# Row statistics and attention gates inside the node update, normalisation and first products in one chunked stage

## The diff under test

The row statistics of the norm are taken in the update, after every seventh tile. The gates lose their own stage: their loads are issued at the start of the update, their VectorE passes follow tiles 16, 24 and 32, their transposes tiles 20 and 28. The loops of VectorE and TensorE over the tiles are written out. One stage then applies the norm chunk by chunk, multiplies, and stores x by chunks. The attention vectors are folded into the weight, so that the eight extra columns come out of the same product.

```diff
-def hgt_update(nc, k):
+def hgt_update(nc, k, norm):
     with ExitStack() as ctx:
         sb = lambda n, s, d=fp32: ctx.enter_context(nc.sbuf_tensor("hu_" + n, s, d))
...
         p_turn, p_out = ps("turn", [P, 2, 512]), ps("out", [P, 2, 512])
         s_x, s_w, s_ch, s_skip, s_sig = (sem(n) for n in ("x", "w", "ch", "skip", "sig"))
         s_sums, s_types, s_turn, s_xT, s_out, s_added = (sem(n) for n in ("sums", "types", "turn", "xT", "out", "added"))
+        gates = gat_gates(nc, k, ctx)
         block = ctx.enter_context(nc.Block())
         @block.sync
...
             sp.dma_start(w[:], k.L0_Wa.rearrange("t (h i) o -> i (t h) o", i=P)).then_inc(s_w, 16)
             sp.dma_start(bias[:], k.L0_ba).then_inc(s_w, 16)
             sp.dma_start(k.x_now[:], k.x.rearrange("(t p) d -> p t d", p=P)).then_inc(s_x, 16)
+            gates.sp_load()
             def load(u, g, turn):
                 if after(u, 2):
...
                 sp.dma_start(types_in[:, g, :], k.node_type[ds(u * P, P)].partition_broadcast(P)).then_inc(s_type[g], 16)
             grouped(sp, T, load)
+            gates.sp_store()
         @block.vector
         def _(dve):
             v = nc.vector
             link = chained(dve, s_ch)
+            norm.dve_begin()
             link(v.tensor_scalar(per[:], k.acc[:, :, D], 1.0, None, ALU.max))
             v.reciprocal(per[:], per[:]).then_inc(s_per, 1)
...
                 o = k.x_now[:, ds(u, 1), :].squeeze(1)
                 v.scalar_tensor_tensor(o, p_out[:, g, 0:D], share[:, ds(u, 1)], o, ALU.mult, ALU.add).then_inc(s_added, 1)
-            grouped(dve, T, tile, last=1)
+            for u in range(T):
+                tile(u, u % 2, u // 2)
+                if (u + 1) % CH == 0:
+                    dve.wait_ge(s_added, u + 1)
+                    norm.dve_stats(u // CH)
+                if u == T // 3:
+                    gates.dve_near(link)
+                if u == T // 2:
+                    gates.dve_low()
+                if u == 2 * T // 3:
+                    gates.dve_last()
         @block.scalar
         def _(act):
...
                     mm(p_out[:, g, 0:D], xT[:, g, c, :], w[:, c, :], start=(c == 0), stop=False)
                 mm(p_out[:, g, 0:D], maskT[:, g, :], bias[:], start=False, stop=True).then_inc(s_out, 1)
-            grouped(pe, T, tile, last=3)
+            for u in range(T):
+                tile(u, u % 2, u // 2)
+                if u == T // 3 + 4:
+                    gates.pe_least()
+                if u == T // 2 + 4:
+                    gates.pe_last()
...
-def node_products(nc, k, name, x, weight, cols, table, bias=None, attention=None, keep=None):
...
-def norm_rows(nc, k, name, x, eps, other=None, scale=None, store=None):
...
-def gat_gates(nc, k):
...
+def gat_gates(nc, k, ctx):
+    sb = lambda n, s, d=fp32: ctx.enter_context(nc.sbuf_tensor("gt_" + n, s, d))
+    sem = lambda n: k.semaphore("gt_" + n)
+    near = sb("near", [P, 3, BLOCKS, P])
+    least = sb("least", [P, 2, BLOCKS])
+    low = sb("low", [BLOCKS, 2 * CARRY + 1])
+    ps = ctx.enter_context(nc.psum_tensor("gt_ps", [P, 2, 512], fp32))
+    p_least = ctx.enter_context(nc.psum_tensor("gt_ps_least", [P, 2, 512], fp32))
+    s_in, s_low, s_turned, s_least, s_last, s_out, s_kept = (
+        sem(n) for n in ("in", "low_s", "turned", "least_s", "last", "out", "kept"))
+    def sp_load():
+        for q, first in enumerate((1, 0, 2)):
+            rows = k.place_ext[first:first + S * P].rearrange("(b s e) -> s b e", s=BS, e=P)
+            for h in range(GHEADS):
+                nc.sync.dma_start(near[h * BS:(h + 1) * BS, q, :, :], rows).then_inc(s_in, 16)
+    def sp_store():
+        nc.sync.wait_ge(s_low, 1)
+        nc.sync.dma_start(k.tot_dram, low[:]).then_inc(s_out, 16)
+        nc.sync.wait_ge(s_out, 16)
+    def dve_near(link):
+        v = nc.vector
+        v.memset(low[:], -BIG)
+        v.tensor_copy(k.src_at[:], k.src_step[:])
+        v.tensor_scalar(k.alone[:], k.acc[:, :, D], 0.0, None, ALU.is_equal)
+        v.wait_ge(s_in, 16 * 3 * GHEADS)
+        for way in (1, 0):
+            same = near[:, 1 + way, :, :]
+            link(v.tensor_tensor(same, near[:, 0, :, :], same, ALU.is_equal))
+            link(v.tensor_scalar(k.gate[:, way, :, :], same, -1.0, BIG, ALU.add, ALU.mult))
+            link(v.tensor_reduce(least[:, way, :], k.gate[:, way, :, :], AX.X, ALU.min))
+        link(v.tensor_copy(near[:, 0, 0, 0:1], near[:, 0, 0, 0:1]))
+        v.tensor_copy(near[:, 0, 0, 1:2], near[:, 0, 0, 1:2]).then_inc(s_least, 1)
+    def dve_low():
+        v = nc.vector
+        v.wait_ge(s_turned, 1)
+        of = lambda a: a.rearrange("b (h s) -> b h s", h=GHEADS)
+        v.tensor_copy(of(low[:, 0:CARRY])[:, :, 1:BS], of(p_least[0:BLOCKS, 0, 0:P])[:, :, 0:BS - 1])
+        v.tensor_copy(of(low[:, CARRY:2 * CARRY])[:, :, 0:BS - 1], of(p_least[0:BLOCKS, 1, 0:P])[:, :, 1:BS])
+        v.tensor_copy(low[:, 2 * CARRY:2 * CARRY + 1], p_least[0:BLOCKS, 0, BS - 1:BS]).then_inc(s_low, 1)
+    def dve_last():
+        v = nc.vector
+        v.wait_ge(s_last, 1)
+        for half in range(2):
+            n = BLOCKS // 2
+            ins = v.tensor_scalar(k.not_last[:, half * n * BS:(half + 1) * n * BS], ps[:, half, 0:n * BS], -BIG, None, ALU.mult)
+        ins.then_inc(s_kept, 1)
+    def pe_least():
+        nc.tensor.wait_ge(s_least, 1)
+        for way in range(2):
+            ins = nc.tensor.transpose(p_least[0:BLOCKS, way, 0:P], least[:, way, :], k.ident[:])
+        ins.then_inc(s_turned, 1)
+    def pe_last():
+        for b in range(BLOCKS):
+            half, n = b // (BLOCKS // 2), b % (BLOCKS // 2)
+            ins = nc.tensor.transpose(ps[:, half, n * BS:(n + 1) * BS], near[0:BS, 2, b, :], k.ident[0:BS, 0:BS])
+        ins.then_inc(s_last, 1)
...
+def first_products(nc, k, norm):
+    x = k.x_now[:]
     with ExitStack() as ctx:
+        s_keep = k.semaphore("gp0_keep")
+        product = row_products(nc, k, ctx, "gp0", x, [(k.L1_W0, 0)], D, k.h_table, (k.L1_a_src0, k.L1_a_dst0))
         block = ctx.enter_context(nc.Block())
         @block.sync
         def _(sp):
+            product.sp_load()
+            kept = k.x_dram.rearrange("(t p) d -> p t d", p=P)
+            for c in range(CHUNKS):
+                t = slice(c * CH, (c + 1) * CH)
+                sp.wait_ge(norm.s_done, c + 1)
+                sp.dma_start(kept[:, t, :], x[:, t, :]).then_inc(s_keep, 16)
+                for u in range(c * CH, (c + 1) * CH):
+                    product.sp_store(u)
+            product.sp_end()
+            sp.wait_ge(s_keep, 16 * CHUNKS)
+        @block.vector
+        def _(dve):
+            norm.dve_apply(0)
+            product.dve_fold()
+            for c in range(1, CHUNKS):
+                norm.dve_apply(c)
+        @block.tensor
+        def _(pe):
+            pe.wait_ge(norm.s_done, 1)
+            product.pe_turn(0)
+            for u in range(T):
+                if u + 1 < T:
+                    pe.wait_ge(norm.s_done, (u + 1) // CH + 1)
+                    product.pe_turn(u + 1)
+                product.pe_multiply(u)
         @block.scalar
         def _(act):
+            norm.act_root(0)
+            for u in range(T):
+                c, i = u // CH, u % CH
+                if i == 0 and c + 1 < CHUNKS:
+                    norm.act_root(c + 1)
+                if u == 0:
+                    product.act_turned(0)
+                if u + 1 < T:
+                    product.act_turned(u + 1)
+                product.act_keep(u)
...
         k.recycle()
         with ExitStack() as first:
             k.x_now = first.enter_context(nc.sbuf_tensor("x_first", [P, T, D], fp32))
-            hgt_update(nc, k)
-            norm_rows(nc, k, "n0", k.x_now[:], 1e-5)
-            node_products(nc, k, "gp0", k.x_now[:], [(k.L1_W0, 0)], D, k.h_table, attention=(k.L1_a_src0, k.L1_a_dst0), keep=k.x_dram)
+            norm = row_norm(nc, k, first, "n0", k.x_now[:], 1e-5)
+            hgt_update(nc, k, norm)
+            first_products(nc, k, norm)
         if upto < 4: return
 -        gat_gates(nc, k)
         gat_pass(nc, k, "ga0")
         k.recycle()
         gat_tail(nc, k, "gu0", k.L1_b0, False, [(k.L1_W1, 0)], D, k.h_table, (k.L1_a_src1, k.L1_a_dst1))
```

More of the change, by code:

```diff
@@ L1546, in tile @@
                 mm(p_out[:, g, 0:D], maskT[:, g, :], bias[:], start=False, stop=True).then_inc(s_out, 1)
-            grouped(pe, T, tile, last=3)
-def node_products(nc, k, name, x, weight, cols, table, bias=None, attention=None, keep=None):
[L1555 to L1558, removed]
-    with ExitStack() as ctx:
[L1560 to L1576, removed]
@@ new lines, in _ @@
+            for u in range(T):
[60 more added lines that the diff above has]
+        ins.then_inc(s_last, 1)
+    class part:
+        pass
+    r = part()
+    r.sp_load, r.sp_store, r.dve_near, r.dve_low, r.dve_last, r.pe_least, r.pe_last = (
+        sp_load, sp_store, dve_near, dve_low, dve_last, pe_least, pe_last)
+    return r
```

(137 more changed lines are left out.)

## The computation

```python
x = layernorm(x + L0(x, ...))            # L0 ends: trans = typed_linear(t, node_type, Wa, ba)
                                         #          a = sigmoid(skip)[node_type]; trans * a + x * (1 - a)
def _gat_conv(x, src, dst, W, a_src, a_dst, b):
    h = (x @ W).reshape(N, HEADS, HID)               # 4 heads of 64
    e_src = einsum('nhd,hd->nh', h, a_src)
    e_dst = einsum('nhd,hd->nh', h, a_dst)
    e = leaky_relu(e_src[src] + e_dst[dst], 0.2)
    ex = exp(e - segment_max(e, dst)[dst])           # softmax over the edges of a destination
    ...
```

## Where the time went without the edit

| what | value |
|---|---|
| median of 3 runs | 8937.27 us (8931.68 to 8975.78) |
| the profiled execution, and its span | 8929.03 us, 8927.2 us |
| busy: TensorE, VectorE, ScalarE, GpSimd | 74%, 57%, 39%, 59% of the span |
| span 3265 to 3488 (update): TensorE busy, VectorE busy | 219.28 us, 111.57 us of 223; granted clock 0.99 |
| span 3488 to 3595 (norm, first products): the same | 25.50 us, 79.46 us of 107; granted clock 0.63 |
| span 3595 to 3690 (products, gate loads): the same | 42.22 us, 53.77 us of 95; granted clock 0.86 |
| first passes of the gates, VectorE, each twice | 3.63, 1.89 and 3.62 us |
| transposes of the gates on TensorE (26) | 3.0 us busy |
| x loaded in the update | issued at 3228.86 us, VectorE waits for it until 3252.45 us |
| later norm with the statistics instruction: aggregation, 49 tiles | 4.0 us busy |

### One profiled run, no edit

One profiled execution on the slowest core, in us unless ns is written; L12 is line 12 of the kernel. 1 busy time (PEld: TensorE's weight loads), 2 busy tenths in 40 slices (PEclk: granted clock), 3 DMA queues, 4 the chain that ended last, 5 costly groups with the idle time before them and its releaser, 6 DMA issues. The chain is left out here.

```text
span 8927.2 us, 118301 instructions
## 1 busy us (share of the span) xinstructions
PE 6565.5 (74%) x26625; PEld 4174.1 (47%) x26625; DVE 5114.0 (57%) x11362; ACT 3478.5 (39%) x8516; POOL 5250.7 (59%) x5176
## 2 busy tenths in 40 slices
PE   1799976888888876477776677774788888855554
PEld 0355543444444445355554555553666663433333
DVE  6322227888888865566666666667555554133334
ACT  0111112333333321355554555552566663333333
POOL 0677746666666610277774577771577770177775
PEclk6899988999999988777777777777899999977777
DMA  0333325555555521455553555553444443333332
GB/s 13 99 121 121 126 106 180 154 148 153 153 152 151 153 79 41 113 151 149 155 151 105 164 150 150 154 152 95 121 130 130 130 121 128 139 104 104 104 104 76
DMA packets 619006, 1123.79 MB, mean 126 GB/s; under 512 B 248839, under 2 KB 365008, under 8 KB 606048
## 3 DMA queue, kind: packets, MB, share of 16 engines
q0 software_dynamic: 251328, 663.04, 26.2%
q1 hardware_dynamic: 353151, 446.27, 15.9%
q10 hardware_dynamic: 14112, 9.64, 0.4%
HBM read 922.45 MB, written 196.02 MB: 125 GB/s over the span
## 5 line engine op out<-in xcount | busy, mean ns | idle before, releaser
L1910 POOL DMA_INDIRECT ga_got<-h_table,src_at x1664 | 1706.2, 1025 | 1188.8 <-POOLq L1785 536.2
L1333 POOL DMA_INDIRECT ag_got<-kr_table,pair_step x832 | 792.6, 953 | 656.6 <-SPq L1310 403.3
L2047 PE MATMUL ga_ps_sum<-ga_got,ga_hot 128*128 128x264 f32 x3328 | 1134.9, 491 | 59.1 <-DVE ga_got L2122 30.8
L970 POOL DMA_INDIRECT hp_got<-kv_table,pair_step x832 | 813.7, 978 | 518.7 <-PE hp_ps_u L1111 209.4
L2659 POOL DMA_INDIRECT ml_got<-p_table,ml_at x832 | 792.9, 953 | 479.0 <-issue 251.5
L1365 PE MATMUL ag_sum<-ag_got,ag_hot 128*128 128x256 f32 x1664 | 597.2, 522 | 461.6 <-DMA ag_got<-kr_table,pair_step 459.4
L483 POOL DMA_INDIRECT sorted_rows<-step_w x782 | 749.4, 958 | 238.8 <-issue 238.8
L2047 PEld LDWEIGHTS ga_ps_sum<-ga_got,ga_hot 128*128 128x128 f32 x3328 | 734.0, 239 | 279.6 <-issue 88.1
L2141 DVE TENSOR_TENSOR acc<-acc,ga_ps_sum 128x264 f32 x1664 | 706.0, 424 | 263.3 <-PE ga_ps_sum L2047 145.0
L1401 DVE TENSOR_TENSOR acc<-acc,ag_sum 128x256 f32 x832 | 350.7, 422 | 690.2 <-PE ag_sum L1365 646.0
L1365 PEld LDWEIGHTS ag_sum<-ag_got,ag_hot 128*128 128x128 f32 x1664 | 411.4, 259 | 647.6 <-issue 401.7
(11 more groups left out here) (444 smaller groups left out, 12034.4 us busy)
## 6 DMA issues: line engine op xcount, KB each, us to landing
ga_place<-place_ext SPq DMA_DIRECT2D x416, 256.0 KB, 4.1
kv_table<-acc SPq DMA_DIRECT2D x49, 2048.0 KB, 7.3
hp_place<-place_ext SPq DMA_DIRECT2D x208, 256.0 KB, 3.5
kr_table<-rp_p_out SPq DMA_DIRECT2D x49, 1024.0 KB, 3.8
ga_got<-h_table,src_at POOLq DMA_INDIRECT x1664, 2.8
ml_attr<-in_edge_attr SPq DMA_DIRECT2D x832, 32.0 KB
hp_got<-kv_table,pair_step POOLq DMA_INDIRECT x832, 3.7
ml_got<-p_table,ml_at POOLq DMA_INDIRECT x832
```

Source lines behind the costliest of these rows:

```text
L970: pool.indirect_dma_start(got[:, slot(g) + q, 0:2 * D], None, k.kv_table, bass.IndirectOffsetOnAxis(ap=k.pair_step[:, s:s + 1], axis=0))\
L1333: pool.indirect_dma_start(got[:, kk % WAYS, q, 0:table_row], None, table, bass.IndirectOffsetOnAxis(ap=numbers[:, s:s + 1], axis=0)).then_ ...
L1910: pool.indirect_dma_start(got[:, slot(g) + q, :], None, k.h_table, bass.IndirectOffsetOnAxis(ap=k.src_at[:, s:s + 1], axis=0))\
L2047: mm(p_sum[:, q, 0:HROW], hot[:, g % 4, q, :], got[:, slot(g) + q, :], start=True, stop=True)\
```

## Forecast, written ahead of the run

Serial stages behind the update, mostly DVE normalisation, products and gates, were taken as removable; TensorE sets the update's end at 4.45 us a tile. 233 - 81 - 48 = 104 us saved; 8937 - 104 = 8833 us, range 8800 to 8865.

## Measured

The edit saved 1.4% of the run time.

The changed kernel takes 8814.21 us (median of 4 runs, 8806.13 to 8838.86) against 8936.39 us (8931.68 to 8975.78): a ratio of 0.9858, 95% interval 0.9824 to 0.9893, about 122 us less. The forecast was 8833 us in a range of 8800 to 8865. The profiled execution took 8806.13 us, with a span of 8804.0 us.

A forecast was written before the change was run, and what follows sets the result against it.

The forecast's parts named there:

- All that stands behind the update, 233 us: Between node update and first attention pass: four serial stages, about 233 us, all removed and replaced by one stage.
- The new product stage takes 81 us: Stage replacing those behind the update: products at 1.39 us a tile, about 10 us ahead, 2 to 3 behind; 81 us.
- The gate block: In the update: gate passes hold DVE some 19.6 us at one tile, only 2 of them slack; costs 17.6 us.
- The statistics cost 10 us in the update: In the update: seven blocks of 3 us against 2 us of slack, the last fully exposed; 10 us.
- The node types wait behind the gate loads, 17 us: Start of the update: twelve gate loads issued ahead of node types, 30 us transfer following x; first tile about 17 us later.
- 28 small transposes cost 3.5 us: On TensorE, added to the update: 28 small transposes cost 3.5 us.
- The rival: Product stage stalls at seven chunked x stores, 80 us; update's remaining tiles at lower clock, 142 us; 9055 us; slower: chance 0.02.
- 48 were forecast: Added to the update by gate passes, statistics, transposes and late node types: together 48 us.
- the 104 us forecast: Whole saving: 233 us removed, less 81 for the new stage and 48 added to the update.

## Afterwards

### Why the prediction was right

The time is inside the range and 19 us below the forecast. The main cause of the 122 us gained is that the norm and the first products are no longer two stages in a row, the one paced by VectorE and the other by VectorE and the stores of its rows: 100.4 us come from these two. VectorE's busy time for them falls from 132.5 to 41.2 us, and most of what is left runs beside TensorE. The gates' move gives 19.8 us. Between the issue of the load of x and the first issue of the attention pass the changed kernel saves 120.2 us, and two kernels that stand between the one before and the changed one divide this:

| part | us | how it was measured |
|---|---|---|
| norm in its new form and by chunks, x stored by chunks | 56.7 | two kernels, both with the new products and a gate stage, that differ in this (448.2 and 391.5 us) |
| products in their new form: attention vectors folded into the weight, no copy of x, four row buffers in place of two | 43.7 | that part alone in the kernel before (491.9 to 448.2 us) |
| gates moved into the update | 19.8 | gates put back alone (371.7 to 391.5 us) |

The parts are steps in one order, each a difference of two single traces, and were not measured in another order. The update, with the same code, took 258.7 and 260.0 us in two of these kernels, so a step is good to some 1.4 us. Inside the first two parts it is not shown how much is less work, how much overlap and, for the products, how much the added buffers: before, ScalarE waited 60.3 us for stores of rows out of two buffers.

The steps of the prediction, in order:

- All that stands behind the update, 233 us, is replaced by one stage: right, though there were three stages and not the four it counts. What follows the last add of the update falls from 233.2 to 73.5 us.
- The new product stage takes 81 us: too long by 10.5, the largest miss. The barrier and this stage take 70.5 us (73.5 less the 3.0 of the last block of statistics). The start was sized well, 9.9 us from the issue of the weights to the first store against 10. The term that failed is the pace, 1.39 us a tile, taken from a later stage that runs the same product code. 48 steps in 58.1 us are 1.21 us a tile here. That later stage is held by VectorE for most of its length, not by its products: VectorE does five passes of 2.02 us for every seven tiles without a pause, a chunk every 10.16 us, or 1.45 us a tile. Only behind its last pass do the products run on faster, which brings the average to 1.39. That two stages with different limits differ by only 0.18 us a tile is luck. The later stage's timeline in the changed kernel, VectorE:

```profile
4789.94 2.02 DVE L2330 TENSOR_TENSOR gu_row<-gu_row,gu_own 128x1792 f32<-128x1792 f32 x1
4791.99 2.02 DVE L2331 TENSOR_TENSOR gu_row<-gu_row,acc 128x1792 f32<-128x1792 f32 x1
4794.05 2.03 DVE L2332 TENSOR_TENSOR gu_row<-gu_row,gu_inverse 128x1792 f32<-128x1792 f32 x1
4796.11 2.03 DVE L2333 TENSOR_TENSOR gu_row<-gu_row,gu_b 128x1792 f32<-128x1792 f32 x1
4798.17 2.02 DVE L2340 TENSOR_SCALAR acc<-gu_row 128x1792 f32<-128x1792 f32 x1
4800.10 2.02 DVE L2330 TENSOR_TENSOR gu_row<-gu_row,gu_own 128x1792 f32<-128x1792 f32 x1
```

- The gate block costs its length less one tile's slack, 17.6 us: right in its mechanism, short by 2.3. It costs 19.9: TensorE waits 17.55 us, the 17.6 forecast, and then runs one tile partly at its lower clock, 5.74 us for 16 matrix products in place of 3.62, which the sum did not count. With one long pass in each of six tiles the stretch was 14.3 us shorter and no tile ran slowly. VectorE is at most one tile ahead, so its idle time of about 2.2 us a tile cannot be saved up.
- The statistics cost 10 us in the update: they cost 9.2 (six times 1.03, and 3.0 behind the last tile). The prediction's own terms, six times 1 us and 3 us, give 9. Moved into the product stage they made the stretch 4.2 us shorter still.
- The node types wait behind the gate loads, 17 us: right in its mechanism, too large by 4.6. The first tile starts 12.4 us later, and with the types of twelve tiles issued first it starts on time again and the stretch is 12.9 us shorter. The term that was too large is the transfer behind x: VectorE has x at 3252.44 us and the types 25.2 us later, not 30. Of the 49.2 us to the first mask, 41.65 pass before SyncE, busy with the twelve gate loads, has issued the first types. They landed 7.5 us later, where 2.8 us is the median. The Trainium skill's page "DMA: Bandwidth & Descriptors", section "Queues, rings and completion order", says that each DMA engine consumes descriptors in ring order. The 7.5 us behind the gate loads against 2.8 agree.
- 28 small transposes cost 3.5 us: about 1.0, what is left of the update's 42.5 us with the last block (12.4, 19.9 and 9.2 for the other terms). The 3.5 us are their busy time in the old gate stage, where the granted clock was 0.50; in the update they are busy for 2.1 us.
- The rival, a product stage that stalls at every chunk's store of x (80 us) and an update at TensorE's lower clock for 32 tiles (142 us), hardly occurred. In the new stage ScalarE waits 4.9 us in all for stores of rows, in five waits, and one tile of the update loses 2.1 us to the lower clock.

In the sum the update with the statistics cost 42.5 us where 48 were forecast, and the product stage 70.5 where 81 were. Both misses point the same way and make up the 16 us between the 104 us forecast and the 120 measured. Inside the update a term that was too small, the gate block, and three that were too large partly cancel.

Not run: the three repairs together (types issued first, gate passes spread, statistics in the product stage). Each alone shortened the stretch, by 12.9, 14.3 and 4.2 us; that the sum holds is not shown.

### What to carry to other kernels

Before the pace of one stage is lent to another, look at which engine held the stage that lends: shared code does not make a shared bound. Work put on an engine that idles a little in every step of a tight loop, and works ahead by one step at most, is free only up to that idle time in each step, so cut it to that size. A load that is issued early for later use must not stand ahead, in the same queue, of small loads that every step needs. When a change merges several things, undo or do them one at a time: here the part that moved most code, the gates, gave 19.8 of 120.2 us.

### What the runs showed of the hardware

One idle stretch cost twice. TensorE waited 17.55 us and its next 16 matrix products took 5.74 us in place of 3.62; the granted clock of the 35 us around was 0.71, against 0.97 before and 1.00 after, so a part of it ran at 1.2 GHz and not 2.4. The changed kernel, stretches (us, busy us of PE, PEld, DVE, ACT and POOL, granted clock, DMA share, GB/s):

```profile
3278.00:3360.00 82.00, 78.41 (x344) 60.40 (x345) 44.99 (x153) 8.84 (x18) 0.00 (x0) 0.97 0.06 15
3360.00:3395.00 35.00, 17.45 (x69) 13.49 (x69) 27.52 (x38) 1.82 (x4) 0.00 (x0) 0.71 0.03 7
3395.00:3527.00 132.00, 128.23 (x593) 98.71 (x592) 73.98 (x254) 12.19 (x24) 0.00 (x0) 1.00 0.06 14
```

The Trainium skill's page "TensorE: Matmul & The Clock Gate", section "Part 1: The HAM clock gate", calls the throttled clock the default, released by activity. The 0.71 around the wait and the 1.00 once the products ran on agree.

The stages ahead of the change, alike in all kernels, differed by up to 39 us between executions: the load of x was issued at 3228.36 us in the changed kernel, and at 3267.29 us with the statistics moved into the product stage. The granted clock from 2400 to 3200 us was 0.96 and 0.91. That the clock is the cause is not shown. The same stretch, first of the changed kernel:

```profile
2400.00:3200.00 800.00, 652.60 (x2552) 338.63 (x2550) 667.06 (x1537) 267.03 (x673) 491.72 (x446) 0.96 0.53 150
```

and of the kernel with the statistics in the product stage:

```profile
2400.00:3200.00 800.00, 663.26 (x2442) 337.94 (x2440) 638.84 (x1476) 257.14 (x649) 482.22 (x436) 0.91 0.51 147
```

Effects of 4 to 14 us could be read only from marks inside one trace, not from the whole time, and there one trace stands for each kernel.
